# Transposed sums from gathered rows: stationary and moving operands of a segment sum exchanged

## What was changed

The exchange of operands: the gathered tile is now stationary, in four 128-column parts (two column groups, each as high and low half), and the mask moves, cut to the nodes that the four tiles of a quad can reach (`QUADS`). A bank now collects the transposed sums of a region of up to 256 nodes, both halves into the same columns. `close` scales and writes them straight into the operand of the gate matmuls (`home`, three places in turn), adding where a region overlaps the one before. `aggT` remains for the hot blocks alone (supers 0 and 1). The order is computed with 0.2 us a tile and without the former `aggT` steps.

```diff
+    def window_of(q):
+        first, last = COLD + 4 * q, min(TE, COLD + 4 * q + 4) - 1
+        return (max(HOT * P, min(n for n in range(N) if first < REACH[n + 1][1])),
+                max(n for n in range(N) if last >= REACH[n][0]) + 1)
+    QUADS = [window_of(q) for q in range(NQ)]
+    QW = max(z - a for a, z in QUADS)
+    RN = 256
+    def regions():
+        made, q = [], 0
+        while q < NQ:
+            base = QUADS[q][0]
+            s = super_of(base // P)
+            z = max(z for z in range(q + 1, NQ + 1) if QUADS[z - 1][1] <= base + RN and
+                    QUADS[z - 1][0] < (start_of(s) + blocks(s)) * P)
+            made.append((base, q, z))
+            q = z
         return made
-    GW = spans()
+    GW = regions()
...
     def free_behind(w):
-        if w < AB + 4:
-            return None
-        if w < HOMES:
-            return ("aggT", 1)
-        return ("aggT", last_super(w - HOMES))
+        s = last_super(w)
+        return ("gates", s - 3) if s >= 4 else None
...
+        homes = [agg_ring[:, 4 * i:4 * i + 4, :].rearrange("p t d -> p (t d)") for i in range(2)]
+        homes = [h.rearrange("p (c n) -> p c n", c=KC) for h in homes]
+        homes.append(WR[:, :, :, :].rearrange("p r k d -> p (r k d)").rearrange("p (c n) -> p c n", c=KC))
+        def home(s):
+            return homes[(s - 1) % 3] if s else aggT
...
-                    fixed.append([("aggT", s)] + quarters(s - 1, 0, 0, 1) + [("gates", s)] +
-                                 quarters(s - 1, 0, 2, 3) + quarters(s - 1, 1, 0, 1))
+                    fixed.append([("gates", s)] + quarters(s - 1, 0, 0, 1, 2, 3) + quarters(s - 1, 1, 0, 1))
...
-                now += 0.03 + 0.2145 * (hi - lo)
+                now += 0.03 + 0.2 * (hi - lo)
...
# TensorE, phase("aggT")
-                    for w in mine:
-                        left = GW[w][0] - start_of(s) * P
-                        lo, hi = max(0, left), min(n, left + P)
-                        parts.append((agg(w), ident[:, lo - left:hi - left], lo, hi))
# TensorE, phase("gates")
-                    read("aggT", s, KC - 1)
-                    if s == 0:
+                    if s < NH:
+                        read("aggT", s, KC - 1)
+                    if s:
+                        pe.wait_ge(agg_done, last_region(s) + 1)
+                    else:
                         pe.wait_ge(late_in[0], 16)
# TensorE, visit
+            def columns(w, lo, n, rows, hot, first=False, last=False):
+                for c in range(KC):
+                    for h in range(2):
+                        mm = nc.tensor.matmul(AG[w % 2][:, c * RN + lo:c * RN + lo + n], rows(h * KC + c), hot,
+                                              start=first and c == 0 and h == 0, stop=last and c == KC - 1 and h == 1,
+                                              skip_group_check=True)
+                return mm
...
-                    mm = nc.tensor.matmul(AG[w % 2][:, :], hot[:, :, i], ring[:, to:to + W],
-                                          start=(c == FIRST_OF[w] and i == lo), stop=(c == LAST_OF[w] and i == hi - 1),
-                                          skip_group_check=True)
+                    mm = columns(w, a - GW[w][0], z - a, lambda j: ring[:, to + j * P:to + (j + 1) * P], hot[:, 0:z - a, i],
+                                 c == FIRST_OF[w] and i == lo, c == LAST_OF[w] and i == hi - 1)
# VectorE, mask
-                nc.vector.tensor_tensor(onehot[:, (c % OR) * 4 * P:(c % OR + 1) * 4 * P].rearrange("p (n t) -> p n t", t=4)[:, :, lo:hi],
-                                        dst16[:, t + lo:t + hi].unsqueeze(1).broadcast_to([P, P, hi - lo]),
-                                        iota_b[:, w % 2, :].rearrange("p (n t) -> p n t", t=4)[:, :, lo:hi],
+                a, z = QUADS[q][0] - GW[w][0], QUADS[q][1] - GW[w][0]
+                made = onehot[:, (c % OR) * 4 * QW:(c % OR + 1) * 4 * QW].rearrange("p (n t) -> p n t", t=4)
+                nc.vector.tensor_tensor(made[:, 0:z - a, lo:hi],
+                                        dst16[:, t + lo:t + hi].unsqueeze(1).broadcast_to([P, z - a, hi - lo]),
+                                        iota_b[:, w % 2, :].rearrange("p (n t) -> p n t", t=4)[:, a:z, lo:hi],
                                         ALU.is_equal).then_inc(oh_ready, 1)
# VectorE, close
-                nc.vector.tensor_reduce(agg(w), AG[w % 2][:, :].rearrange("p (h d) -> p d h", h=2), AX.X,
-                                        ALU.add).then_inc(agg_done, 1)
+                bank = AG[w % 2][:, :].rearrange("p (c n) -> p c n", c=KC)
+                base, met = GW[w][0], TOP[w - 1] if w else GW[0][0]
+                if w:
+                    dve.wait_ge(agg_done, w)
+                for s, lo, hi in pieces(base, met):
+                    to = home(s)[:, :, lo - start_of(s) * P:hi - start_of(s) * P]
+                    nc.vector.scalar_tensor_tensor(to, bank[:, :, lo - base:hi - base], 1 / SCALE, to, ALU.mult, ALU.add)
+                for s, lo, hi in pieces(met, TOP[w]):
+                    last = nc.vector.tensor_scalar(home(s)[:, :, lo - start_of(s) * P:hi - start_of(s) * P],
+                                                   bank[:, :, lo - base:hi - base], 1 / SCALE, None, ALU.mult)
+                last.then_inc(agg_done, 1)
```

More of the change, by code:

```diff
@@ L214, in build @@
     REACH = [reach(n) for n in range(N + 1)]
[L216 to L228, removed]
+    def window_of(q):
[14 more added lines that the diff above has]
+            q = z
         return made
-    GW = spans()
+    GW = regions()
     NG = len(GW)
-    def span_of(t):
-        return max(w for w in range(NG) if t >= GW[w][1])
+    TOP = [QUADS[z - 1][1] for _, _, z in GW]
     def own(w):
@@ L244, in last_super, with last_region, pieces @@
     def last_super(w):
[L245 to L249, removed]
+        return super_of((TOP[w] - 1) // P)
+    def last_region(s):
+        return max(w for w in range(NG) if GW[w][0] < (start_of(s) + blocks(s)) * P)
+    def pieces(lo, hi):
+        made = []
+        while lo < hi:
+            s = super_of(lo // P)
+            z = min(hi, (start_of(s) + blocks(s)) * P)
+            made.append((s, lo, z))
+            lo = z
+        return made
+    assert GW[0][0] == HOT * P and TOP[-1] == N and TOP == sorted(TOP) and all(own(w) <= TOP[w] - GW[w][0] <= RN for w in range(NG))
+    assert all(QUADS[q][0] == HOT * P for q in range(NQ) if COLD + 4 * q < TH)
     def lowest(t):
@@ L253, in lowest @@
             return GRAIN * min(b for b in range(HOT * P // GRAIN) if t < reach((b + 1) * GRAIN)[1] or (b + 1) * GRAIN == HOT * P)
-        return GW[span_of(t)][0] if t < TE else 0
+        return QUADS[(t - COLD) // 4][0] if t < TE else 0
     def highest_hot(t):
@@ L261, in highest @@
             return highest_hot(t)
-        return GW[span_of(t)][0] + P if t < GW[-1][1] else 2 * PAD_DST
+        return QUADS[(t - COLD) // 4][1] if t < TE and QUADS[(t - COLD) // 4][1] < N else 2 * PAD_DST
     def segments(f, n):
@@ L295, in build @@
     CHOSEN = [(s, k, lo, hi) for s in range(NH) for k in range(NK) for lo, hi in nodes_in(s, k)]
-    SHORT = min([4] + [k for s, k, _, _ in CHOSEN if s])
+    SHORT = 4
     assert start_of(1) * P <= 512 and HOT <= start_of(2)
-    CHUNKS = sorted((q, w) for w, (_, t, z) in enumerate(GW) for q in range((t - COLD) // 4, (z - 1 - COLD) // 4 + 1))
+    CHUNKS = [(q, w) for w, (_, a, z) in enumerate(GW) for q in range(a, z)]
     FIRST_OF = {w: min(c for c, (_, o) in enumerate(CHUNKS) if o == w) for w in range(NG)}
     LAST_OF = {w: max(c for c, (_, o) in enumerate(CHUNKS) if o == w) for w in range(NG)}
-    assert all(FIRST_OF[w] < LAST_OF[w] for w in range(NG))
-    DONE_WITH = [max(c for c, (o, _) in enumerate(CHUNKS) if o == q) for q in range(NQ)]
+    assert NH == 2 and all(q == c for c, (q, _) in enumerate(CHUNKS))
     def tiles_of(c):
-        q, w = CHUNKS[c]
-        return (max(0, GW[w][1] - COLD - 4 * q), min(4, GW[w][2] - COLD - 4 * q))
+        return 0, quad_tiles(CHUNKS[c][0])
     def quad_tiles(q):
@@ L322, in general_of @@
         return GW[i][0], own(i), (HOT + i) * 6 // (HOT + NG)
-    HOMES = AB + 4 + NK - SHORT
     def free_behind(w):
-        if w < AB + 4:
-            return None
-        if w < HOMES:
-            return ("aggT", 1)
-        return ("aggT", last_super(w - HOMES))
+        s = last_super(w)
+        return ("gates", s - 3) if s >= 4 else None
     with ExitStack() as ctx:
@@ L394, in build @@
         dst16 = sb("dst16", [P, TW - COLD], F16)
-        iota_b = sb("iota_b", [P, 2, 4 * P], F16)
+        iota_b = sb("iota_b", [P, 2, 4 * RN], F16)
         rowT = sb("rowT", [P, TW], I32)
-        onehot = sb("onehot", [P, OR * 4 * P], F16)
+        onehot = sb("onehot", [P, OR * 4 * QW], F16)
         hT = big[:, :].rearrange("p (c n) -> p c n", c=HC)
@@ L480, in build @@
         g_rows = sb("g_rows", [P, GT, W], F16)
-        g_hot = sb("g_hot", [P, GT, P], F16)
```

(72 more changed lines are left out.)

## The computation

```python
S = layernorm(x)[src]                               # one row per edge
msgs = where(rel == r, relu(relu(S @ W[r].T + b[r]) @ W[r].T + b[r]), msgs)   # r = 0, 1
agg = segment_sum(msgs, dst, num_segments=3125)
gates = agg @ W_ih.T + b_ih + b_hh
i, f, g, o = split(gates, 4)
hn = sigmoid(o) * tanh(sigmoid(i) * tanh(g))
x = x + relu(relu(hn @ W1.T + b1) @ W2.T + b2) @ W3.T + b3
n = layernorm(x)
w = n @ wr + br                                     # the upper half by w is selected
x = x + n + selected * w * (gelu(n @ w1 + b1) @ w2 + b2)
```

## Baseline

| quantity | value |
| --- | --- |
| median of 3 runs | 705.64 us |
| profiled execution, own time | 705.05 us |
| its span, first to last instruction | 703.2 us |
| mean granted TensorE clock | 0.978 |
| TensorE matmul busy | 653.3 us (93%) |
| VectorE busy | 414.1 us (59%) |
| GpSimd busy | 399.6 us (57%) |
| GpSimd gathers (line 1011) | x369, busy 367.0 us, mean 995 ns |
| matmuls on gathered tiles (line 1383) | x369, busy 95.3 us, mean 388 ns |
| their weight loads | x369, busy 41.5 us, mean 115 ns |
| VectorE masks for gathered tiles (line 1748) | x115, busy 45.1 us, mean 423 ns |
| 190 to 400 us: TensorE, GpSimd busy | 197.79 us, 160.34 us (164 instructions) |
| 400 to 600 us: TensorE, GpSimd busy | 200.00 us, 153.70 us (153 instructions) |
| 600 to 650 us: TensorE, GpSimd busy | 46.29 us, 3.22 us (4 instructions) |

### One profiled run, no edit

How to read it: one execution, slowest core, us unless ns; L and a number is a source line. 1 busy time by engine, 2 the same in 40 slices (tenths; PEclk the granted TensorE clock), 3 DMA queues, 4 the chain that set the end, 5 groups by cost and what they waited for, 6 DMA issues and landing times.

```text
span 703.2 us, 9378 instructions
## 1 busy us (share of the span) xinstructions
PE 653.3 (93%) x3023; PEld 424.8 (60%) x3023; DVE 414.1 (59%) x1336; ACT 233.8 (33%) x403; POOL 399.6 (57%) x1087
## 2 busy tenths in 40 slices
PE   3999996899999999999769999999999999899886
PEld 1676665466666666666235575575666666478565
DVE  6768979998888888843360262253235127215575
ACT  1353342444333433312313323413323332143601
POOL 3132330677777777777777777777777777200000
PEclk9999999799999999999869999999999999999998
DMA  9320132233333333337333333333333333100005
GB/s 277 95 86 19 48 116 75 83 103 103 104 105 106 98 99 105 105 106 262 104 105 99 97 99 105 104 101 98 103 97 105 103 96 100 48 0 1 1 1 182
DMA packets 37880, 67.62 MB, mean 96 GB/s; under 512 B 7951, under 2 KB 25376, under 8 KB 37824
## 3 DMA queue, kind: packets, MB, share of 16 engines
q0 software_dynamic: 17712, 48.39, 24.0%
q1 hardware_dynamic: 19296, 17.77, 7.9%
q10 hardware_dynamic: 816, 0.79, 0.5%
HBM read 57.17 MB, written 9.75 MB: 95 GB/s over the span
## 4 chain that ended last, share of the span: by engine, by line
PE 41%; POOL 31%; DVE 12%; issue 11%; ACT 2%; DMA 2%; POOLq 0%; SPq 0%; DVEq 0%
POOL ring L1011 31%; PE BIG L1218 10%; PE SM L1362 7%; PE SM L1286 6%; PE BIG L1347 4%; PE AG L1383 4%; PE BIG L1177 3%; PE AG L1188 2%; PE SM L1188 2%; PE BIG L1158 1%; PE BIG L1240 1%; DVE half_b L1504 1%; DVE oh_key L1542 1%; PE SM L1261 1%; DVE oh_key L1476 1%
## 5 line engine op out<-in xcount | busy, mean ns | idle before, releaser
L1011 POOL DMA_INDIRECT ring<-message_table,rowT x369 | 367.0, 995 | 141.6 <-issue 109.7
L1383 PE MATMUL AG<-ring,onehot 128*128 128x512 f16 x369 | 95.3, 388 | 9.6 <-DMA ring<-message_table,rowT 9.6
L1286 PE MATMUL SM<-half_b,late 128*128 128x256 f32 x400 | 94.8, 382 | 0.9 <-ACT late L1128 0.6
L1286 PEld LDWEIGHTS SM<-half_b,late 128*128 128x128 f32 x400 | 74.4, 190 | 17.2 <-issue 3.4
L1218 PE MATMUL BIG<-fT,half_a 128*128 128x512 f32 (+1 forms) x192 | 83.2, 579 | 0.0
L1383 PEld LDWEIGHTS AG<-ring,onehot 128*128 128x128 f16 x369 | 41.5, 115 | 53.3 <-DMA ring<-message_table,rowT 13.5
L1218 PE MATMUL BIG<-half_b,half_a 128*128 128x512 f32 (+2 forms) x200 | 73.0, 521 | 0.5 <-ACT half_b L1100 0.5
L1362 PE MATMUL SM<-late,half_a 128*128 128x512 f16 x250 | 69.9, 381 | 0.8 <-ACT half_a L1084 0.7
L1128 ACT ACTIVATE late<-BIG,fb 128x512 f32<-128x512 f32 (+2 forms) x56 | 35.6, 641 | 85.0 <-PE BIG L1218 85.0
L1542 DVE TENSOR_SCALAR oh_key<-iota,lists 128x150 f16<-128x150 f16 (+8 forms) x224 | 57.0, 307 | 7.0 <-PE BIG L1347 6.4
L1084 ACT ACTIVATE half_a<-BIG 128x500 f16<-128x500 f32 (+8 forms) x76 | 37.9, 515 | 67.3 <-PE BIG L1347 59.1
(11 more groups left out here) (188 smaller groups left out, 847.5 us busy)
## 6 DMA issues: line engine op xcount, KB each, us to landing
ring<-message_table,rowT POOLq DMA_INDIRECT x369, 2.8
message_table<-late SPq DMA_DIRECT2D x10, 512.0 KB, 3.6
out<-X SPq DMA_DIRECT2D x24, 128.0 KB
X<-in_x SPq DMA_DIRECT2D x4, 512.0 KB, 6.7
half_a<-in_f SPq DMA_DIRECT2D x1, 1024.0 KB, 8.9
half_b<-in_f SPq DMA_DIRECT2D x1, 1024.0 KB, 13.0
message_table<-late SPq DMA_DIRECT2D x2, 384.0 KB, 2.9
half_a<-in_w_ih_t SPq DMA_DIRECT2D x1, 768.0 KB, 4.9
```

The lines of the kernel that those rows point to most:

```text
L1011: nc.gpsimd.indirect_dma_start(ring[:, to * W:(to + 1) * W], None, table, bass.IndirectOffsetOnAxis(ap=rowT[:, t:t + 1], axis=0)).then_inc ...
L1286: last = nc.tensor.matmul(bank, hidden_of(s)[:, c, j * P:(j + 1) * P], F2[:, c, :], start=(c == 0), stop=(c == HC - 1))
L1383: mm = nc.tensor.matmul(AG[w % 2][:, :], hot[:, :, i], ring[:, to:to + W], start=(c == FIRST_OF[w] and i == lo), stop=(c == LAST_OF[w] and ...
```

## Measured

Run time went down by 1.6%.

The changed kernel takes 695.27 us (median of 10 runs, 692.80 to 699.99) where the kernel before takes 706.42 us (median of 10 runs). The ratio is 0.9836, 95% interval 0.9806 to 0.9866: faster by 11 us, not by the 27 forecast, and 1.3 us outside the range. The profiled execution took 694.26 us and spans 692.4 us. Ratios leave out the one slow run on record, 711.56 us for the order with fewer identity matmuls, at a mean clock of 0.968 where its other runs had 0.975 to 0.980.

What follows compares the result with a forecast made beforehand. Gathers and a backlogged TensorE were taken as bounds; 16 us of identity matmuls plus 28 us on tiles gave up to 44 us, about 27 of it reaching the end: 678 us, 8 in 10 between 663 and 694.

Steps and rivals of the forecast that it cites:

- counted only as a limit: Fixed order, computed with 0.2 us a tile: moves less work ahead than TensorE saves, so TensorE will wait for gathers.
- Four matmuls would cost 0.14 us a tile, saving 28 us: Tiles on TensorE: four matmuls of 55 to 75 columns replace one of 512, saving 0.075 us on each of 369.
- 16 us of identity matmuls go: TensorE's aggT steps: 148 identity matmul records at about 0.109 us each disappear, 16 us.
- What TensorE saves before 607 us shortens what is left behind the gathers: TensorE from 400 to 607 us: it carries a backlog, so savings shorten the rest while gathers keep their pace.
- a wait of TensorE, 3.48 us near 603 us: End of the gathers: TensorE waits 3.48 us for a gather, then still has 96 us of work in fixed order.
- took 27 of 44 us as gained: Whole kernel: of up to 44 us TensorE work saved, about 27 us reaches the end.
- Slower if weight loads of changing rows don't hide: Tile matmuls: at 112 ns a load, 0.45 us a tile adds 87 us, less 16, about 776 us; slower 0.09.

Runs made afterwards that it cites:

- the order with fewer identity matmuls: Kernel before with its fixed order computed nearly as for the changed kernel and 120 of 148 identity matmul records left out: 693.18 us, ratio 0.9781.

## Review

### Why the prediction was wrong: the price of a moving column, and who waits for whom

**The main cause of the measured gain.** The time is the end of the last gathered tile plus what TensorE's fixed order puts behind it. The change made the work behind it 76.4 us instead of 96.1 and let the last tile end 8.9 us later (616.0 instead of 607.1 us): 11 us. It took both halves of the change: the order alone, on the kernel before with all its matmuls, was worth 1.0%; leaving out 120 of 148 records of identity matmuls alone 0.3%; both together 2.2%. The change got 1.6%. That it came out faster was forecast, but only in part for this reason: with dearer tiles TensorE's work on tiles and identity matmuls fell by 3 us in all, and the new order, which the prediction counted only as a limit, carried much of the gain.

**"Four matmuls would cost 0.14 us a tile, saving 28 us": this step failed.** A tile costs 93.9 / 369 = 0.254 us, so the tiles cost 14 us more instead of 28 less. The prediction took its price from matmuls of 80 columns that lie side by side and follow each other after 0.035 us. The columns of a mask lie 8 bytes apart, since a quad's four tiles are interleaved for VectorE: matmuls of 76 such columns follow each other after 0.070 us. With the same number of matmuls, weight loads and columns, but adjoining columns, they follow after 0.035 us, all tiles take 49.0 us, and the kernel takes 687.2 us. The layout of the operand that became the moving one was in the diff (`hot[:, 0:z - a, i]` of a buffer `(n t)`, t = 4) and was not priced. The Trainium skill, SBUF — State Buffer, section "Door 1: The DMA port swizzle", says that SBUF is read at full bandwidth as long as at least two accesses hit each 16-byte line, and puts the free stride at 8 bf16 elements; a step of four fp16 elements should have been free by it. The measurement contradicts that here, 0.070 us against 0.035. The same note of the Trainium skill also says that each access that crosses to a new line pays a penalty, without a size.

**"16 us of identity matmuls go": right.** The aggT steps went from 26.8 to 10.5 us.

**"What TensorE saves before 607 us shortens what is left behind the gathers": this step failed too.** TensorE was busy 200 of 200 us from 400 to 600 us, but it was not alone in setting the pace: gathers are issued one every 1.30 us from 125 us to 603 us, and the order fixes which work stands behind the last of them. What the prediction read as a wait of TensorE, 3.48 us near 603 us, is the time of the last gather from issue to landing; TensorE itself was idle for 2.07 and 0.88 us ahead of the last five tiles. So it had already caught up with the gathers there, and work saved ahead of them could only lengthen these waits unless later work moved ahead too. Under the old order 13 us of removed work gave 1.7 us; most of the rest became waits, of 3.75, 3.25 and 2.89 us ahead of the last three groups of tiles, and time at half clock. With adjoining columns 45 us of removed work gave 8 us more, and TensorE waited 35.7 us for gathers. So even with the tile at the forecast price the time is 687 us, inside the stated range but 9 us above the forecast: of the 17 us that were missed, 8 are the price of the tile, and 9 remain without it. The prediction expected waits, but took 27 of 44 us as gained; with 31 us less on tiles and 16 us of identity matmuls gone, 19 were gained.

**"Slower if weight loads of changing rows don't hide": not so.** With adjoining columns, 128x128 fp16 weight loads that change for every matmul hide down to 0.025 us a matmul (16 to 51 columns), where the prediction feared 0.112 us a load. The Trainium skill, TensorE: Matmul & The Clock Gate, section "Back-to-back issue gap", gives an issue floor of about 25 ns for short matmuls, which agrees. The same section of the Trainium skill gives 81 ns for a 128-column matmul in a stream with weight loads, which does not: the counting matmuls of the hot blocks, with adjoining columns and a weight load each, took 44 ns at 100 columns and 65 ns at 150 here.

**What it did not see.** In the kernel before TensorE lost time at 330 to 400 us, in the waits between the dense layers of super 0, the first four blocks: 11 us idle, and the granted clock at 0.83 of full speed from 330 to 360 us and 0.91 from 360 to 400, among waits of some 3 us for gathers and one of 4.5 us for VectorE. The changed kernel has 5 us idle there, as it reaches the stretch with landed tiles left over and has the aggT step of super 1 to fill in. That step moved early gave the kernel before 0.6% by itself; put back in the changed kernel it made no difference that the runs resolve (697.17 us against 695.27).

The stream of gathers also starts later: at 127.8 to 127.9 us in all three traces of the changed kernel and its variants, at 125.0 to 126.3 us in the five of the kernel before and its variants. With adjoining columns, where after the first no gather waited for a free place in the ring, the last one was issued at 607.2 us instead of 603.2, and the last tile waited for it: these 4 us are part of the 9 that remain, as far as the chain shows, and no run took them out. In the changed kernel one gather waited 3.4 us for TensorE to free its place, at 505 us. Why the stream starts later stays open.

Open: a mask that is made with a tile's columns side by side was not tried, nor what making it so would cost VectorE; with adjoining columns read from the same masks the sums were mixed up, and only the time counts.

### What to carry to other kernels

When operands change places, price the new moving operand by its layout: look for rows of the same step between columns, not only the same number of columns. Where a program's order is fixed and a stream of gathers sets its pace, work taken off an engine turns into waits unless the order also moves work ahead of the last item of the stream; read the end of that item and the span behind it first, and sum from there. A change that alters the model behind the order is two changes, and each can be run alone.

### What the runs showed of the hardware

- A moving operand whose fp16 columns lie 8 bytes apart passed at 0.92 to 0.96 ns a column from 50 to 77 columns (48 ns at 50, 58 at 62, 72 at 77), with adjoining columns at some 0.45 (28 ns at 61 or 62, 35 at 77), at the full clock of 2.4 GHz. At 16 columns both took 25 ns.
- Half clock (1.2 GHz) was granted where TensorE had been waiting for gathers: in the kernel before it was 0.50 of full between 350 and 355 us, around waits of 3.05 and 3.11 us. With adjoining columns the clock was 0.78 of full between 360 and 400 us, and 49.0 us of tiles came with 57.2 us of idle time and some 14 us lost to the clock, where the change as made had 25.4 and 6.
